# Dilation by tensor_reduce, group norm steps and base addition on ScalarE, large transfers in pieces

### What is the reference?

```python
x = x + dilation3x3(_gn(x))          # maximum over 3x3, padded with -2
x = x + mamba(_gn(x))                # pixel-unshuffle by 4: 4096 tokens of 128 channels
x = x + conv3x3(_gn(x)) + bias2
x = x + conv3x3(_gn(x)) + bias3

# mamba, for each token t; 256 inner channels, 32 states
u  = layernorm(u) * gamma + beta
xc = silu(causal_conv4(u @ Wx) + conv_b);  z = u @ Wz
dt, B, C = split(xc @ Wxp);  dt = softplus(dt @ Wdt + dt_b)
h  = h * exp(dt * A) + (dt * xc) * B          # h: 256 x 32
y  = (h * C).sum(states) + xc * D
out = (y * silu(z)) @ Wout
```

### What does the change do?

The dilation of a band of four rows used four `tensor_tensor` maxima over all four rows; now it is four `tensor_reduce` maxima, each over two rows and a window of three neighbours (rows first, then columns) given as an overlapping access pattern. ScalarE takes over the group norm steps between the two TensorE products, the shift, the halo scales and the border row. x1 + norm(x1) was an addition on GpSimd of x1 and g1; now ScalarE makes it from x1 with scale 1 + rstd. The loads of raw (one of 2 MB) and x1 (eight of 256 KB) are issued in four pieces and the output stores in four groups, each piece in another state. Some places move by a few states.

```diff
-GS = 5
+GS = 4
...
-GATE, STORE_X2, BASE = 2, OUT + 1, 8
+GATE, STORE_X2, BASE = 2, OUT + 1, 10
...
-VAR_AT = {"joint": (0, 27), "z1": (4, 0), "x1": (6, 27)}
-DIL_SLOTS, STORE_ROWS = (6, 8, 10, 12, 14, 16, 18), 21
+VAR_AT = {"joint": (0, 26), "z1": (4, 0), "x1": (6, 27)}
+DIL_SLOTS, ADD_DILATED, STORE_ROWS = (6, 9, 11, 13, 15), 18, 21
 PAD_PARTS = 4
 PAD_NORM = ("joint", "z1")
-PADDED_AT = ((0, 30), (4, 4))
-EDGES_AT = ((1, 2), (4, 8))
+PADDED_AT = ((0, 28), (4, 3))
+EDGES_AT = ((1, 0), (4, 8))
 LOAD_Z = (0, STORE_X2 + 1)
-RAW_STATS, Z_STATS, X1_STATS = (0, 6), (0, 14), (6, 17)
-X1_LOAD = (6, BASE + 1)
+RAW_STATS, Z_STATS, X1_STATS = (0, 9), (0, 14), (6, 18)
+X1_LOAD, X1_PIECES, RAW_PIECES = (6, BASE + 1), 4, 4
+RAW_DMAS = RAW_PIECES + 2
...
-            def load_raw(image):
+            def load_raw(image, piece):
                 img = x[bass.ds(image, 1)].rearrange("o c (g r) w -> (o c g) (r w)", r=BAND)
-                sp.dma_start(raw[:, 1:BAND + 1, :], img).then_inc(raw_in, 16)
-                sp.dma_start(raw[1:P, 0:1, :], img[0:P - 1, (BAND - 1) * W:]).then_inc(raw_in, 16)
-                sp.dma_start(raw[0:P - 1, BAND + 1:, :], img[1:P, 0:W]).then_inc(raw_in, 16)
+                rows = BAND // RAW_PIECES
+                sp.dma_start(raw[:, 1 + piece * rows:1 + (piece + 1) * rows, :],
+                             img[:, piece * rows * W:(piece + 1) * rows * W]).then_inc(raw_in, 16)
+                if piece == 0:
+                    sp.dma_start(raw[1:P, 0:1, :], img[0:P - 1, (BAND - 1) * W:]).then_inc(raw_in, 16)
+                    sp.dma_start(raw[0:P - 1, BAND + 1:, :], img[1:P, 0:W]).then_inc(raw_in, 16)
...
-            def load_x1(number):
+            def load_x1(number, channels):
                 sp.wait_ge(x1_rows_out, number * (BANDS * 16) + BANDS * 16)
-                for ch in range(C):
+                for ch in channels:
                     sp.dma_start(x1[ch * R * R:(ch + 1) * R * R, :].rearrange("p (t w) -> p t w", w=TW),
...
-            def store_output(b, image, conv="conv"):
+            def store_output(b, image, k, conv="conv"):
                 sp.wait_ge(side_emptied, read(b, conv, 1, NC - 1))
-                for k in range(BANDS):
-                    for r in range(R):
-                        rows = raw[k * C * R + r:(k + 1) * C * R:R, 1:BAND + 1, :]
-                        sp.dma_start(out_rows(image, k * R + r), rows).then_inc(stored, 16)
+                for r in range(R):
+                    rows = raw[k * C * R + r:(k + 1) * C * R:R, 1:BAND + 1, :]
+                    sp.dma_start(out_rows(image, k * R + r), rows).then_inc(stored, 16)
...
-                            load_raw(image_ahead)
+                        if c == 0 and s in range(0, 2 * RAW_PIECES, 2):
+                            load_raw(image_ahead, s // 2)
...
-                            load_x1(b + 1)
+                        if c == X1_LOAD[0] and 0 <= s - X1_LOAD[1] < X1_PIECES:
+                            n = C // X1_PIECES
+                            load_x1(b + 1, range((s - X1_LOAD[1]) * n, (s - X1_LOAD[1] + 1) * n))
...
+                            if (c, s - 1) == EDGES_AT[n]:
...
-                        if CONV_AT[1, NC - 1][-1] + 2 == c * S + s:
-                            store_output(b, image_behind)
+                        k = c * S + s - CONV_AT[1, NC - 1][-1] - 2
+                        if 0 <= k < BANDS:
+                            store_output(b, image_behind, k)
...
-            def make_base(b, c):
-                pool.wait_ge(g1_done, chunk(b, c + 1))
-                pool.wait_ge(x2_out, chunk(b, c, 16) + 16)
-                at = (c + 1) % NC
-                pool.tensor_tensor(x2[:, at % 2], x1[:, at * T:(at + 1) * T], g1[:, :], ALU.add).then_inc(base_done, 1)
...
+            def group_deviation(b, name):
+                lo, hi = NORMS[name]
+                at = norm_number(b, name) * GS
+                act.wait_ge(side_filled, used(b, "gn_mean", name))
+                act.activation(g_mean[:, lo:hi], side_ps[:, 0:hi - lo], ACT.Copy, scale=-1.0).then_inc(side_emptied, 1)
+                act.wait_ge(side_emptied, read(b, "gn_mean", name))
+                for n in range(lo, hi):
+                    made = act.activation(g_dev[:, n:n + 1], mv[:, n, 0:1], ACT.Square, bias=g_mean[:, n:n + 1])
+                made.then_inc(gs, 1)
+                act.wait_ge(gs, at + 2)
+                for n in range(lo, hi):
+                    made = act.activation(g_var[:, n:n + 1], g_dev[:, n:n + 1], ACT.Identity, bias=mv[:, n, 1:2])
+                made.then_inc(gs, 1)
             def group_rstd(b, name):
                 lo, hi = NORMS[name]
...
                 act.activation(g_log[:, lo:hi], side_ps[:, 0:hi - lo], ACT.Ln, bias=eps_col[:, :]).then_inc(side_emptied, 1)
                 act.wait_ge(side_emptied, read(b, "gn_var", name))
                 act.activation(g_rstd[:, lo:hi], g_log[:, lo:hi], ACT.Exp, scale=-0.5).then_inc(ga, 1)
+                act.wait_ge(ga, norm_number(b, name) + 1)
+                if lo == X1:
+                    act.activation(base_scale[:, :], g_rstd[:, X1:X1 + 1], ACT.Identity, bias=1.0)
+                for n in range(lo, hi):
+                    made = act.activation(g_shift[:, n:n + 1], g_mean[:, n:n + 1], ACT.Identity, scale=g_rstd[:, n:n + 1])
+                made.then_inc(gs, 1)
+                act.wait_ge(gs, norm_number(b, name) * GS + GS)
...
+            def halo_scales(number):
+                for side in range(2):
+                    keep, fill = halo_keep[:, 2 * side:2 * side + 1], halo_keep[:, 2 * side + 1:2 * side + 2]
+                    act.activation(halo[:, 2 * side:2 * side + 1], keep, ACT.Identity,
+                                   scale=g_rstd[:, RAW:RAW + 1]).then_inc(dil, 1)
+                    act.activation(halo[:, 2 * side + 1:2 * side + 2], keep, ACT.Identity, bias=fill,
+                                   scale=g_shift[:, RAW:RAW + 1]).then_inc(dil, 1)
...
+                if k in (0, BANDS - 1):
+                    side, row = (0, 0) if k == 0 else (1, R + 1)
+                    act.activation(norm[:, row:row + 1, 1:W + 1], raw[:, k * R + row:k * R + row + 1, :], ACT.Identity,
+                                   bias=halo[:, 2 * side + 1:2 * side + 2],
+                                   scale=halo[:, 2 * side:2 * side + 1]).then_inc(dil, 1)
+            def make_base(b, c):
+                act.wait_ge(x2_out, chunk(b, c, 16) + 16)
+                at = (c + 1) % NC
+                act.activation(x2[:, at % 2], x1[:, at * T:(at + 1) * T], ACT.Identity, bias=g_shift[:, X1:X1 + 1],
+                               scale=base_scale[:, :]).then_inc(base_done, 1)
             def make_g1(b, c):
                 at = (c + 2) % NC
                 act.wait_ge(proj_filled, used(b, "center", c))
-                act.wait_ge(base_done, chunk(b, c + 1))
...
-                            if VAR_AT[name] == (c, s - 1):
+                            if MEAN_AT[name] == (c, s):
+                                group_deviation(b, name)
+                            if VAR_AT[name] == (c, s):
                                 group_rstd(b, name)
+                                if name == "joint":
+                                    halo_scales(b + 1)
                         for n in range(2):
                             part = c * S + s - PADDED_AT[n][0] * S - PADDED_AT[n][1]
-                            if part == 0:
-                                shift_ready(b, PAD_NORM[n])
                             if 0 <= part < PAD_PARTS:
                                 pad(b, n, part)
                         if 1 <= c <= BANDS and s == DIL_SLOTS[0]:
                             normalise_band(b + 1, c - 1)
+                        if s == BASE:
+                            make_base(b, c)
                         if s == NEXT_G1:
-                            if c == NC - 2:
-                                shift_ready(b, "x1")
...
-            def group_deviation(b, name):
-                lo, hi = NORMS[name]
-                at = norm_number(b, name) * GS
-                dve.wait_ge(side_filled, used(b, "gn_mean", name))
-                dve.tensor_copy(g_mean[:, lo:hi], side_ps[:, 0:hi - lo]).then_inc(side_emptied, 1)
-                dve.wait_ge(side_emptied, read(b, "gn_mean", name))
-                dve.tensor_tensor(g_dev[:, lo:hi], mv[:, lo:hi, 0], g_mean[:, lo:hi], ALU.subtract).then_inc(gs, 1)
-                dve.wait_ge(gs, at + 2)
-                dve.tensor_tensor(g_dev[:, lo:hi], g_dev[:, lo:hi], g_dev[:, lo:hi], ALU.mult).then_inc(gs, 1)
-                dve.wait_ge(gs, at + 3)
-                dve.tensor_tensor(g_var[:, lo:hi], g_dev[:, lo:hi], mv[:, lo:hi, 1], ALU.add).then_inc(gs, 1)
-            def group_shift(b, name):
-                lo, hi = NORMS[name]
-                dve.wait_ge(ga, norm_number(b, name) + 1)
```

(95 more changed lines are left out.)

### What does the profiler show before the change?

One profiled execution on the slowest core, in us unless ns is written; L12 is line 12 of the kernel. 1 busy time (PEld: TensorE's weight loads), 2 busy tenths in 40 slices (PEclk: granted clock), 3 DMA queues, 4 the chain that ended last, 5 costly groups with the idle time before them and its releaser, 6 DMA issues.

```text
span 15620.4 us, 161058 instructions
## 1 busy us (share of the span) xinstructions
PE 12518.6 (80%) x26824; PEld 4912.5 (31%) x26824; DVE 14588.6 (93%) x13134; ACT 8590.8 (55%) x15334; POOL 13980.9 (90%) x6232
## 2 busy tenths in 40 slices
PE   4888878887887887878878788887888888788786
PEld 1333333333333333333333333333333333333332
DVE  6999999999999999999999999999999999999996
ACT  3555555555555555555555555555555555555553
POOL 5989989899898998989989898998989999899895
PEclk9999989999999898999999899999999999999898
DMA  3343433433434343343433434343343333434333
GB/s 95 103 115 107 109 114 102 122 103 106 116 104 120 100 109 115 105 118 104 110 115 105 117 103 116 107 109 114 102 122 103 106 117 105 120 101 109 116 103 84
DMA packets 1248863, 1701.30 MB, mean 109 GB/s; under 512 B 399212, under 2 KB 548148, under 8 KB 1245428
## 3 DMA queue, kind: packets, MB, share of 16 engines
q1 hardware_dynamic: 1247700, 1689.55, 38.6%
HBM read 1525.54 MB, written 124.13 MB: 106 GB/s over the span
## 4 chain that ended last, share of the span: by engine, by line
DVE 26%; issue 26%; POOL 20%; PE 19%; SPq 4%; DMA 3%; ACT 1%; DVEq 1%; POOLq 1%; ACTq 0%
POOL hc L646 15%; DVE h L1167 13%; PE y_ps L947 12%; DVE u_in L1151 8%; POOL u_in L621 3%; PE proj_ps L903 3%; DMA c_sb<-bc_dram 2%; SPq L431 1%; SPq L499 1%; PE b_ps L995 1%; PE side_ps L934 1%; DVE stats L1042 1%; PE side_ps L958 1%; DVEq L1165 1%; DVE norm L1122 1%
## 5 line engine op out<-in xcount | busy, mean ns | idle before, releaser
L646 POOL TENSOR_TENSOR hc<-h,c_sb 128x1024 f32<-128x1024 f32 x4096 | 9781.5, 2400 | 1182.8 <-DVE h L1167 696.7
L947 PE MATMUL y_ps<-hc,ident 128*128 128x512 f32 x16400 | 8584.4, 653 | 1013.0 <-POOL hc L646 1006.4
L1167 DVE TENSOR_TENSOR_SCAN h<-a_ps,carry,u_in 128x512 f32<-128x512 f32 x7168 | 8798.9, 1264 | 390.4 <-POOL hc L646 253.1
L751 ACT ACTIVATE a_ps<-dt,a_neg 128x512 f32<-128x512 f32 x8192 | 5605.2, 689 | 6147.0 <-DVE h L1167 6129.7
L947 PEld LDWEIGHTS y_ps<-hc,ident 128*128 128x128 f32 x16400 | 3276.4, 207 | 4849.4 <-issue 3119.9
L1151 DVE TENSOR_TENSOR u_in<-dtx,b_ps 128x1024 f32<-128x1024 f32 x2816 | 3364.0, 1195 | 142.1 <-PE b_ps L995 116.3
L621 POOL TENSOR_TENSOR u_in<-dtx,b_sb 128x1024 f32<-128x1024 f32 x1281 | 3088.3, 2411 | 0.1
L995 PE MATMUL b_ps<-b_parts,select 96*128 96x512 bf16 x2816 | 1156.0, 411 | 1493.6 <-DVE u_in L1151 1484.9
L1167 DVE TENSOR_TENSOR_SCAN h<-a_ps,u_in 128x512 f32<-128x512 f32 x1024 | 1205.5, 1204 | 208.9 <-POOL hc L646 184.4
L995 PEld LDWEIGHTS b_ps<-b_parts,select 96*128 96x128 bf16 x2816 | 283.5, 101 | 3104.2 <-DVE u_in L1151 2611.7
L958 PE MATMUL side_ps<-padded,w_main 128*128 128x512 f32 x1632 | 894.3, 634 | 154.2 <-DVE z L1134 71.7
(11 more groups left out here) (99 smaller groups left out, 6671.0 us busy)
## 6 DMA issues: line engine op xcount, KB each, us to landing
c_sb<-bc_dram SPq DMA_DIRECT2D x4100, 256.0 KB, 3.2
b_sb<-bc_dram SPq DMA_DIRECT2D x1283, 256.0 KB, 3.2
raw<-x SPq DMA_DIRECT2D x17, 2048.0 KB
x_dram<-vmax SPq DMA_DIRECT2D x68, 512.0 KB, 4.7
x<-x_dram SPq DMA_DIRECT2D x136, 256.0 KB, 8.0
z<-x_dram SPq DMA_DIRECT2D x68, 512.0 KB, 8.3
out<-raw SPq DMA_DIRECT2D x272, 128.0 KB
x_dram<-x SPq DMA_DIRECT2D x129, 256.0 KB, 3.8
```

Of the source, the lines that this page charges most:

```text
L646: pool.tensor_tensor(hc[:, ring_at(c * S + s, HC_RING)], h[:, ring_at(c * S + s, H_RING)], c_sb[:, s // C_GROUP % C_RING, s % C_GROUP:s % ...
L751: act.activation(a_ps[:, a_slot(c * S + s, half)], dt[:, c % 2, half], ACT.Exp, scale=a_neg[:, at:at + 1]).then_inc(a_made, 1)
L947: mm = pe.matmul(y_ps[:, half], ident[:, :], hc[:, ring_at((c * S + s) % (NC * S), HC_RING), half], start=False, stop=(s == S - 1), skip_g ...
L1167: dve.tensor_tensor_scan(h[:, r, half], a_ps[:, a_slot(c * S + s, half)], u_in[:, s % U_RING, half], start, ALU.mult, ALU.add).then_inc(h_ ...
```

### How fast was the old version?

| What | busy us | share or count |
|---|---|---|
| VectorE (DVE) | 14588.6 | 93% |
| GpSimd (POOL) | 13980.9 | 90% |
| TensorE (PE) | 12518.6 | 80% |
| ScalarE (ACT) | 8590.8 | 55% |
| dilation on DVE, L1116, L1118, L1120, L1122: 116.2 + 153.7 + 119.4 + 124.9 | 514.2 | 68 of each |
| border rows on DVE, L1109 | 47.9 | 34 |
| group norm steps and halo scales on DVE, L1067 to L1078 and L1092, L1095: 4.8 + 2.1 + 41.1 + 2.9 + 55.0 + 18.7 + 73.1 + 36.2 + 4.8 + 2.0 + 7.3 + 37.6 | 285.6 | 328 |
| ScalarE's normalisations of x1 into g1, L760 | 103.5 | 130 |

### What did the forecast say?

VectorE, busy 93% of the span, was taken to bound the kernel. Freed VectorE time, pieces and late decays gave 385 + 150 - 40 = about 500 us less: 15,120 us, range 14,930 to 15,380 us.

### Did it help?

Run time went down by 2.7%.

The changed kernel takes 15185.49 us (median, 15182.0 to 15191.09) against 15618.4 us for the kernel before in the same session: 433 us less, a ratio of 0.9725 with a 95% interval of 0.9708 to 0.9742. It is faster, and the time lies in the range forecast.

A forecast was written before the change was run, and what follows sets the result against it.

The forecast's parts named there:

- small group norm steps: Steps between the TensorE products: moving them off VectorE frees 285.6 us, and the two border rows 47.9 us.
- late decays: ScalarE gains activations and small steps and waits for TensorE in its queue, so decays sometimes come late: minus 40 us.
- 128x1 step: On VectorE, such an operation takes 2029 ns because with both inputs in SBUF it seems to wait for GpSimd's running multiply.
- Four reductions: In the dilation on VectorE, they replace four maxima: 462 us against 514.2 for 68 bands, 52 us off VectorE.
- The strongest way to slower: Overlapping-window reductions take 3.4 us each (411 us more), ScalarE's waits hold decays (77 us): about 15,775 us; chance of slower 0.05.
- Transfers in pieces: Loads and stores in pieces act on GpSimd's 325.9 us of waits for C rows: 150 us gained.
- base additions: GpSimd loses 167.5 us of these additions, which mostly turns into slack.
- add after the dilation: GpSimd's add, 4041 ns against about 2400 for the same shape, may shorten; that mostly turns into slack.

### Why the prediction came out right, and which terms were off

**Main cause.** The small group norm steps off VectorE bring some 60% of the gain: with these, the halo scales and the border rows alone moved to ScalarE, the kernel took 15351.2 us against 15613.0, 262 us less of the 433 in all. The prediction took them as 333.5 us of freed VectorE time and allowed 40 us for late decays. The direction and the order were right; the term was too large by 32 us (293 against 262). VectorE's wait for ScalarE's decays rose by 64 us in that run, and in the changed kernel by 49.5 us, against the 40 allowed. The reason given, that ScalarE waits for TensorE between these steps, did not hold: only four such waits stand in that run's trace, 158.0 us at the start and the end, as in the kernel before (four, 164.0 us), and only 1.4 us of late decays stand behind a moved norm step. They stand behind a band's normalisation with the border row after it and behind the silu activations.

**Mechanism.** It was forecast that a 128x1 step takes 2029 ns because its two SBUF inputs wait for GpSimd's multiply. This was right, though GpSimd's other instructions hold such a step up too, not the multiply alone. Left on VectorE but written with one tensor input and a per-partition scalar, the same step took 212 ns and the kernel 15427.0 us, 186 us less than before. So 186 of the 262 us were to be had without another engine. How the other 76 divide between the change of engine, the border rows and the small moves of other work in that run is not measured.

**Dilation.** Four reductions were to replace four maxima, "at most 2.0 us and likelier 1.7 us each", 462 us in all against 514.2 (the 2261 ns quoted for a maximum of 1024 elements is that of 1032): measured 1901 ns over rows and 1728 ns over columns, 493.5 us in all, which saves 20.7 us of busy time instead of 52. The net effect is near the forecast for another reason. With the four maxima put back the kernel took 15243.2 us, 58 us over the kernel after, though VectorE was busy 28 us less with them; GpSimd's multiply took 232 us more. A GpSimd instruction that starts beside a two-input maximum lasts 3305 ns in the mean, beside a reduction 2354. A reduction has one input and does not hold GpSimd up, which the prediction said in a sentence and did not put into the sum. That the result came near the forecast 52 us is therefore partly luck. The strongest way to slower, a reduction at half the assumed rate (3.4 us), did not come.

**Transfers in pieces.** Loads and stores issued in pieces were to gain 150 us; measured 93 (with all transfers whole the kernel took 15278.6 us). This step failed in part: it counted only what GpSimd waits for C rows. That wait did fall, from 325.9 to 150.2 us, most of it thanks to the stores (112 us to none in the chunk that issues them). But x1 in four pieces arrives too late for VectorE's statistics, and VectorE's wait for it rose from 25.1 to 150.0 us. With x1 whole and the rest in pieces the kernel took 15138.1 us, 47 us under the kernel after: this part of the change costs time.

**GpSimd.** That its 167.5 us of base additions mostly turn into slack was right: put back, they cost 24 us (15209.8 us), with intervals that overlap. That its add after the dilation (4041 ns) might shorten was wrong: it took 4057 ns with reductions on VectorE and 4049 with maxima, so they are not what makes it long.

**The sum.** Predicted 385 + 150 - 40 = 495, rounded to 500; measured 433. The parts measured singly are 262 + 58 + 24 + 93 = 437 us (the first against the kernel before, the others against the kernel after), so they add up almost without interaction. The forecast time of 15,120 us was 65 us low: 57 of these are the pieces and 32 the norm steps with their late decays, less the 24 of GpSimd that were not counted and 6 of the dilation (58 against 52); the remaining 6 are mostly the rounding of 495 to 500. That the total came so close owes something to errors that went against each other.

### What carries over to other kernels?

On a VectorE that sets the time beside a busy GpSimd, look for tiny instructions with long means, and compare their ends in the timeline with the ends of GpSimd's instructions; a per-partition statistic can be given as the scalar operand of a one-input form, or go to ScalarE. For large maxima count what two inputs cost GpSimd, not only their length on VectorE. Spread stores that share a queue with a ring of small loads, but keep whole what another engine waits for soon.

### What was not expected of the hardware?

- A group norm step as a one-input `tensor_scalar` on 128x1 took 182 to 216 ns every time, but the border rows, a `tensor_scalar` on 128x256 in the kernel before, took 386 to 2279 ns. The Trainium skill, "SBUF — State Buffer", section "Who interferes with whom", says that `tensor_scalar` can enter a mode that takes both ports, when its operands allow. The trace of the kernel before fits this: 29 of the 34 border rows started while a GpSimd instruction ran, and each ended 0.15 us after that one ended; the five others took 386 to 416 ns. No run varies the size, so what parts the two cases is not shown.
- A reduction over windows of three took 1901 ns for 1548 inputs with neighbours a row apart and 1728 ns for 1536 inputs with neighbours side by side, 10% more for under 1% more inputs. No run here says why.
- GpSimd's add with permuted columns takes 4057 ns where a multiply of the same size takes 2359 ns. With two-input maxima on VectorE it takes 4049 ns.
- SyncE issues one 128 KB store of output rows every 0.96 us, the issuing instruction alone taking 0.71 us in the mean; for a C row of 256 KB that instruction mostly takes 0.32 us.
